# Moving vector work and down projections within a fused attention and FFN block

## The diff under test

It moves operations and adds or removes none. In rows 1 to 7 the down projection of the two blocks with query halves goes between the gate and the query's second half, no longer behind the up projection. The second low part of o goes behind the first fold of a unit. The four normalisations of the next row go from slots 18 to 21 to slots 10, 12, 14 and 16. In row 0 the Wo splits go from the start of the even slots 12, 16, ... 32 to the end of the units of slots 13, 17, 21, 25, 29 and 31, and the load of query weight 6 goes from behind the stacks of group 2 to behind those of group 3.

```diff
-    NORMALISED_SLOT = 18
+    NORMALISED_SLOTS = (10, 12, 14, 16)
...
-    WO_SPLIT_SLOT = {4 * g + 4: g for g in range(2, NKV)}
+    WO_SPLIT_SLOT = {4 * g + 5: g for g in range(2, NKV - 1)} | {31: NKV - 1}
...
# SyncE, stacks and loads
-                    if n == 2:
+                    if n == (2 if b else 3):
                         load_wq(b, 6)
...
# ScalarE, a unit
                     for n in (2 * u, 2 * u + 1):
                         if not b and n in WQ_SPLIT_SLOT:
                             wq_high(WQ_SPLIT_SLOT[n])
-                        if not b and n in WO_SPLIT_SLOT:
-                            wo_high(WO_SPLIT_SLOT[n])
...
                     read_values(2 * u + 1)
                     if not u:
                         value_mix(2)
+                    if not b and 2 * u + 1 in WO_SPLIT_SLOT:
+                        wo_high(WO_SPLIT_SLOT[2 * u + 1])
                     if u:
                         o_copy(u - 1)
...
# VectorE
-            def o_low(row, pair):
+            def o_low(row, pair, a):
                 i = 2 * pair % TT
-                for a, done in ((1, tr_read), (0, o_split)):
-                    dve.wait_ge(o_copied, row * STEPS + 2 * pair + 2 - a)
-                    low(o_half(1, i, a), O_half[a].rearrange("p s m q -> p m s q"), o_half(0, i, a)).then_inc(done, 1)
+                dve.wait_ge(o_copied, row * STEPS + 2 * pair + 2 - a)
+                low(o_half(1, i, a), O_half[a].rearrange("p s m q -> p m s q"), o_half(0, i, a)
+                    ).then_inc(tr_read if a else o_split, 1)
...
                     if u >= 2:
-                        o_low(b, u - 2)
+                        o_low(b, u - 2, 1)
                     next_input = 2 * u == X_SLOTS[1] and b + 1 < BATCH
                     if next_input:
                         x_low(b + 1, 0)
                     if u < UNITS - 1:
                         fold(2 * u)
+                    if u >= 2:
+                        o_low(b, u - 2, 0)
...
-                        if not b and n in WO_SPLIT_SLOT:
-                            wo_low(WO_SPLIT_SLOT[n])
...
-                        if 0 <= n - NORMALISED_SLOT < TT and b + 1 < BATCH:
-                            row_normalised(b + 1, n - NORMALISED_SLOT)
+                        if n in NORMALISED_SLOTS and b + 1 < BATCH:
+                            row_normalised(b + 1, NORMALISED_SLOTS.index(n))
...
+                    if not b and 2 * u + 1 in WO_SPLIT_SLOT:
+                        wo_low(WO_SPLIT_SLOT[2 * u + 1])
...
# TensorE, FFN
                         for part, name in enumerate(("gate", "up")):
+                            if alternate and part and b:
+                                down(j - 2)
                             if alternate:
                                 project(b, "q", n, part)
                             hidden(name, j)
...
-                        if j >= 2:
+                        if j >= 2 and not (alternate and b):
                             down(j - 2)
```

More of the change, by code:

```diff
@@ L904, in _ @@
                     if b and not j:
-                        o_low(b - 1, STEPS // 2 - 1)
+                        o_low(b - 1, STEPS // 2 - 1, 1)
+                        o_low(b - 1, STEPS // 2 - 1, 0)
                     elif b:
@@ L970, in _ @@
                                 products(row, kind, m, part)
-            o_low(BATCH - 1, STEPS // 2 - 1)
+                    if not b and 2 * u + 1 in WO_SPLIT_SLOT:
+                        wo_low(WO_SPLIT_SLOT[2 * u + 1])
+            o_low(BATCH - 1, STEPS // 2 - 1, 1)
+            o_low(BATCH - 1, STEPS // 2 - 1, 0)
             wo_add(BATCH - 1, NKV - 1, 1)
```

## What the kernel has to compute

```python
xn = _layernorm(x, axis=-1)
# attention
q, k, v = xn @ Wq, xn @ Wk, xn @ Wv           # by heads, then RoPE on q and k
scores = einsum('bgrtd,bgsd->bgrts', qg, k) / sqrt(64)
allowed = (j <= i) & (i - j < 128)
attn = softmax(where(allowed, scores, -inf))
attention = einsum('bgrts,bgsd->bgrtd', attn, v).reshape(...) @ Wo
# FFN
h = fwht(xn * SU_ug) / 64
h = silu(h @ W_gate.T * (Wscale_gate * 64)) * (h @ W_up.T * (Wscale_up * 64))
ffn = fwht(h * SU_dp) / 64 @ W_down.T * (Wscale_dp * 64)
out = x + attention + ffn
```

## Where the time went without the edit

| what | value |
|---|---|
| median of three runs | 1272.94 us (1270.57 to 1273.37) |
| the profiled execution's own time | 1271.77 us |
| its span in the trace | 1269.8 us |
| TensorE (PE) busy | 1248.3 us, 98% |
| VectorE (DVE) busy | 908.3 us, 72% |
| ScalarE (ACT) busy | 784.9 us, 62% |
| GpSimd (POOL) busy | 641.6 us, 51% |
| granted TensorE clock | full speed in all slices |
| DMA | 137.56 MB, 35.5% of 16 engines on the largest queue |

### One profiled run, no edit

How to read it: one execution, slowest core, us unless ns; L and a number is a source line. 1 busy time by engine, 2 the same in 40 slices (tenths; PEclk the granted TensorE clock), 3 DMA queues, 4 the chain that set the end, 5 groups by cost and what they waited for, 6 DMA issues and landing times.

```text
span 1269.8 us, 38064 instructions
## 1 busy us (share of the span) xinstructions
PE 1248.3 (98%) x14574; PEld 1059.4 (83%) x14574; DVE 908.3 (72%) x1617; ACT 784.9 (62%) x2862; POOL 641.6 (51%) x655
## 2 busy tenths in 40 slices
PE   8999999999999999999999999999999999999997
PEld 4788888888888888888888888888888888888886
DVE  5878875788647886488855888558884688745875
ACT  3477762777628775387744867457673677626775
POOL 5346652466425654266641766327653276524663
PEclk9999999999999999999999999999999999999999
DMA  6415535144152342434332343314424144241431
GB/s 225 122 52 175 167 105 150 54 127 135 40 150 78 110 132 64 121 102 128 92 98 86 111 134 93 113 55 124 125 90 129 61 115 154 63 133 36 135 99 51
DMA packets 72354, 137.56 MB, mean 108 GB/s; under 512 B 15600, under 2 KB 29424, under 8 KB 72176
## 3 DMA queue, kind: packets, MB, share of 16 engines
q1 hardware_dynamic: 71040, 134.41, 35.5%
q10 hardware_dynamic: 1136, 0.73, 0.2%
HBM read 72.17 MB, written 12.58 MB: 67 GB/s over the span
## 4 chain that ended last, share of the span: by engine, by line
PE 81%; DVE 8%; ACT 6%; SPq 2%; issue 2%; DMA 1%; DVEq 0%; ACTq 0%
PE PROJ L978 15%; PE PROJ L980 14%; PE PROJ L979 14%; PE S L1134 9%; PE TR L1148 8%; PE O L1165 5%; ACT e_sb L646 4%; PE O L1177 4%; PE TR L1165 4%; PE S L980 2%; PE S L979 2%; PE S L978 2%; DVE negmax L893 2%; DVE prod L780 1%; DVE o_lo L736 1%
## 5 line engine op out<-in xcount | busy, mean ns | idle before, releaser
L646 ACT ACTIVATE e_sb<-S,negmax 128x128 f32<-128x128 f32 x1024 | 363.9, 381 | 27.3 <-DVE negmax L893 24.9
L514 POOL TENSOR_TENSOR e_sb<-e_sb,rinv 128x512 f32<-128x512 f32 x256 | 264.1, 1040 | 44.4 <-DVE rinv L898 44.1
L522 POOL TENSOR_SCALAR_AFFINE_SELECT p_cur<-pt_sb 128x512 f32<-128x512 f32 x192 | 122.4, 639 | 259.2 <-ACT pt_sb L656 258.4
L656 ACT ACTIVATE pt_sb<-TR 128x512 f32<-128x512 f32 x256 | 154.3, 603 | 130.9 <-PE TR L1148 130.6
L646 ACT ACTIVATION_READ_ACCUMULATOR e_sb<-S,negmax 128x1 f32 x1024 | 225.3, 220 | 0.0
L780 DVE TENSOR_TENSOR prod<-PROJ,rope_sb 128x1024 f32<-128x1024 f32 x160 | 192.6, 1212 | 43.0 <-PE PROJ L980 39.0
L893 DVE TENSOR_REDUCE negmax<-S 128x4 f32<-128x512 f32 x256 | 176.9, 691 | 8.8
L1134 PE MATMUL S<-k_stack,q_stack 64*64 64x64 f32 (+2 forms) x5632 | 179.9, 266 | 1.4 <-ACT e_sb L646 1.2
L1134 PEld LDWEIGHTS S<-k_stack,q_stack 64*64 64x64 f32 x5632 | 160.2, 133 | 8.6 <-ACT e_sb L646 5.2
L490 POOL TENSOR_TENSOR qy<-prod 128x512 f32<-128x512 f32 x64 | 82.2, 1284 | 161.3 <-DVE prod L780 161.3
L1148 PE MATMUL TR<-ident,e_sb 128*128 128x128 f32 x1024 | 158.9, 278 | 3.6 <-ACT pt_sb L656 3.4
(11 more groups left out here) (105 smaller groups left out, 2876.9 us busy)
## 6 DMA issues: line engine op xcount, KB each, us to landing
q_stack<-qy SPq DMA_DIRECT2D x512, 64.0 KB, 2.1
wq_ring<-wq_split_d SPq DMA_DIRECT2D x56, 512.0 KB, 4.7
wo_ring<-wo_split_d SPq DMA_DIRECT2D x56, 512.0 KB, 3.6
k_stack<-ky SPq DMA_DIRECT2D x256, 64.0 KB, 2.8
x_in<-x SPq DMA_DIRECT2D x8, 512.0 KB, 4.6
wq_split_d<-wq_ring SPq DMA_DIRECT2D x8, 512.0 KB, 4.8
wo_split_d<-wo_ring SPq DMA_DIRECT2D x8, 512.0 KB, 3.6
out<-acc SPq DMA_DIRECT2D x16, 256.0 KB, 4.2
```

The lines of the kernel that those rows point to most:

```text
L514: nc.gpsimd.tensor_tensor(e, e, r, ALU.mult).then_inc(norm_done, 1)
L646: last = nc.scalar.activation(e_sb[:, n % 2, r, :], s_heads(n, 1)[:, r, :], ACT.Exp, bias=negmax[:, n % 2, r:r + 1], accum_out=rowsum[:, n ...
L656: nc.scalar.activation(pt_sb[:, n % 4, :, :], TR[:, :, :], ACT.Copy).then_inc(t_copied, 1)
```

## A guess before measuring

TensorE was taken as the bound, busy 98% of the span, with only 21.5 us idle to win. 3.3 + 1.0 + 0.7 - 0.5 + 1.0 = 5.5 us, with late matmuls about 6: 1272.9 to 1267.0 us, range 1263.0 to 1270.5.

## On the chip

The edit hardly moved the run time (-0.36%).

The changed kernel takes 1266.79 us (median of 7 runs, 1266.44 to 1267.17), the kernel before in the same comparison 1271.3 us (7 runs, 1270.57 to 1274.59). The ratio is 0.9964, 95% interval 0.9955 to 0.9973: faster by 0.36%, 4.5 us by the medians. The runs before spread over 4.0 us, those after over 0.7 us.

What follows compares the result with a forecast made beforehand.

Steps and rivals of the forecast that it cites:

- a gain of 1.2 us: Row 0: 1.0 us from the wait at a Wo load, 0.7 us from the last Wo split, 0.5 us given back.
- The reason given for the 1.02 us: Row 0, 117.57 us: ScalarE stood at Wo group 2's high part until its load landed; earlier load, later high part: -1.0 us.
- The step on the normalisations: Rows 1 to 6: one normalisation per unit, with VectorE slack, should remove six TensorE idle times of 0.55 us: -3.3 us.
- The step on o's second low part: Ahead of the first fold, 0.33 us of VectorE is freed, counting mostly near the last row's end: -1 us.
- The step on the down projections: FFN: the down projection covers the query's second-half wait, but the next gate then has the same wait: zero.
- A loss in row 0: Row 0, units 6 and 8: VectorE is nearly full there, so 0.5 us was given back.
- The rival that was named: Normalisations only move their stall, or a Wo load comes late at slot 31: about 1273.5 us; no chance of its own.

## Review

### Why the time was right and its terms were not

The time forecast, 1267.0 us, is 0.2 us from the measured 1266.79 us, and that nearness is luck. The forecast started from 1272.94 us, the median of three runs, while the kernel before took 1271.3 us over seven. From there it took off about 6 us, and the change gained 4.5 us. The two errors, 1.6 us and 1.4 us, cancel. Of the gain itself, more than half (3.3 of 5.5 us) was forecast from a step that gave nothing.

- **The largest part of the gain is row 0, where the splits of Wo moved.** Measured from its first scores to those of the next row, it took 154.60 us in the changed kernel. In three traces with the splits in the old places it took 157.31, 156.47 and 156.00 us (0.1 us of the last is saved by the down projections of row 1's FFN). With nothing but the splits moved it took 154.99 us, so they save 1 to 2.3 us, depending on the execution that is compared. By the times this run took 1270.1 us and the kernel before 1271.45 us beside it: 1.35 us, at the edge of the noise (ratio 0.9981 to 1.0). The prediction gave row 0 a gain of 1.2 us, which is within this. What went are mainly two waits. ScalarE had stood at weight loads (2.02 us at one in the first trace, 0.25 and 1.16 us at two in the second) with the copy that TensorE needed queued behind them, and TensorE idled for 1.02 us in the first and 0.58 us in the second. And TensorE had waited 0.71 us for the last split in all three. How the whole of the gain splits into waits was not traced to the end.
- **The reason given for the 1.02 us was half right.** The prediction said that the high part of Wo stood in ScalarE's way until its load landed, and that an earlier load and a later high part would both cure it. The earlier load was not needed for it: with the splits alone moved row 0 took 154.99 us, with the load moved too 154.98 us. And the 1.02 us is no constant of the kernel: it was absent from two other traces with the old row 0.
- **The step on the normalisations failed.** It said that one per unit instead of two would remove six idle times of 0.55 us in TensorE's unit 11 (a unit is two steps of attention), 3.3 us in all, because the chain went back through them on VectorE. (There were seven: row 0, which it left out, has one too.) They were on that chain, but taking them away only uncovers the next one. The changed kernel with the normalisations back in their old slots has rows 1 to 6 in 922.12 us, with them moved in 922.21 us. Unit 11, where transposes of x stand for a projection, lasts 5.95 us where its neighbour lasts 6.58 us, and does not cover the loop of the attention. Once o's second low part is behind the fold, the wait is set by transposes, copy, four exponentials and copy: 0.27 us wherever the normalisations stand. Without o's move the normalisations do help a little: 921.18 us for the six rows with them, 922.20 us with the down projections moved alone, so 0.17 us a row and not 0.55 us.
- **The step on o's second low part was right at the end and missed its price.** It forecast 1 us, mostly in the last row; measured there are 0.7 us (95.46 to 94.75 us over its units 0 to 15). It said nothing of the units where x's low parts are made: o's low part stands ahead of the second one there, and the next row's key projection waits 0.27 us for it, seven times. With o's part put back, rows 1 to 6 are 1.03 us and row 0 is 0.52 us shorter, and the whole, at 1266.49 us, is no slower than the 1266.79 us of the changed kernel. So this move costs what it gains, or more.
- **The step on the down projections had the mechanism and missed its size.** It said that the wait moves from the query's second half to the next gate, and that this is worth zero. The wait moves, but shrinks: three matmuls and the wait take 0.78 us there instead of 0.85 us, twice a row. With only this moved, the six rows are 0.79 us shorter (922.20 against 922.99 us), which is as much as the whole change gains in them.
- **A loss in row 0 was foreseen, with a cause that is half of the true one.** The prediction set 0.5 us aside because VectorE is nearly full in units 6 and 8, where the normalisations now stand with the splits. TensorE waits for o's low part behind both units, for 0.25 us each. With the normalisations put back these waits are gone and row 0 takes 154.26 us and not 154.60 us; but with o's second low part put back they are gone as well, and it takes 154.08 us. It is the two moves together that make the loss.
- **The rival that was named came true in part.** It said that the normalisations of rows 1 to 6 might only move their stall, and that the time would then be about 1273.5 us. Their gain did fail to come, and the time was 1266.79 us all the same, by the other steps. Its other half, a load of Wo that comes late for the last split, did not happen: TensorE waits for no split in the changed kernel.

By the spans, 1269.8 to 1265.5 us: row 0 with the next FFN 2.7 us, rows 1 to 6 0.8 us, the end of the last row 0.7 us, the start 0.1 us. Against the second trace of the kernel before row 0 gains 1.9 us and not 2.7 us, and is still the largest of them. What makes the runs before spread over 4.0 us and those after over 0.7 us stays open. The earlier load was not run by itself, and ten runs with neither it nor the splits, only the down projections moved, lay within 1.7 us.

### What to carry to other kernels

An operation on the chain that ended last is worth the distance to the next chain, not its own time. Before counting a wait away, look at what the unit's shortest loop needs (here transposes, copy, exponentials, copy) and at whether the unit holds enough work of the bound engine to cover it. A preparation that waits for a load belongs behind the copies that the bound engine needs, so that a load that lands late in some executions delays no copy. One move can take back what another gives: with the normalisations moved the six rows took 921.18 us, with o's low part moved as well 922.21 us. So measure the moves one by one and in pairs. And take a second trace of the kernel before ahead of any explanation of a wait that ends on a load.

### What the runs showed of the hardware

The load of a 256 KB part of Wo took different times in executions of the same kernel. In the first trace of the kernel before it was issued at 111.86 us and landed at 116.29 us, 4.4 us later; in the second it was issued at 111.22 us and ScalarE went on at 114.26 us, 3.0 us later. ScalarE stood at it for 2.02 us and for 0.25 us, and in the second trace for 1.16 us at a later load of Wq. A single trace thus gave a wait of 1.02 us on TensorE that another trace of the same program does not have. The Trainium skill, page "DMA: Bandwidth & Descriptors", section "Latency and other measured facts", has the latency of HBM at 0.2 us on average and 2 us at high load; whether that made the 1.4 us here, no run shows.

A normalisation of one shape took VectorE 0.38 us or 0.88 us within one unit. VectorE's timeline of the kernel before, and then GpSimd's:

```profile
300.67 0.38 DVE L763 TENSOR_SCALAR xn<-x_in,moments,rstd 128x256 f32<-128x256 f32 x1
...
302.10 0.88 DVE L763 TENSOR_SCALAR xn<-x_in,moments,rstd 128x256 f32<-128x256 f32 x1
```
```profile
301.79 1.04 POOL L514 TENSOR_TENSOR e_sb<-e_sb,rinv 128x512 f32<-128x512 f32 x1
```

The long one was given to VectorE while GpSimd multiplied the exponentials (301.79 to 302.83 us), and it ended 0.15 us after that operation. The other stretched ones end 0.15 us after it as well. In rows 0 to 6 of that trace, 14 normalisations began while this multiplication ran; they took 0.62 to 0.89 us, and the other 14 took 0.38 us. In rows 1 to 6 of the changed kernel none meets GpSimd, and all take 0.38 to 0.39 us. The Trainium skill, page "SBUF — State Buffer", section "Who interferes with whom", says that a `tensor_scalar` can enter a mode with two ports and is then blocked for as long as a GpSimd operation holds the shared pair; the two ends agree with it. So the price of a normalisation depends on where it falls, 0.4 to 0.9 us. The change took all of these stretched ones out of rows 1 to 6, and the rows became no shorter by it (922.12 us with the normalisations put back, 922.21 us in the changed kernel): less time of VectorE is not less waiting of TensorE.
